# Layer 0 of a four-layer decoder kernel: the context variance and the gate convolution are put ahead of the output weights on TensorE

## The chip, the cores and the metric

The program runs on all 8 cores of one Trainium2 chip. Each core holds the whole of one sequence's inputs, repeats the early layers for its whole sequence, and in the last layers computes only its own 128 tokens of the output; no core talks to another. The metric is the device time of the slowest core, in microseconds. The eight cores run the same instructions on different data, and their traces differ in when transfers land and in the TensorE clock that is granted, so the slowest core decides.

## The reference, cut to what matters

The reference is a decoder of four layers, each with a self-attention-like block, a block over a context of 77 tokens and a feed-forward block, and a layer norm after every one. The change lies in the first block of layer 0 (a gated convolution) and in the context's norm for the block behind it:

```python
def _L0_attn_ref(u, W_in, b_in, short_w, short_b, inner_w, inner_b, W_out, b_out):
    x = jnp.einsum('bld,de->ble', u, W_in) + b_in          # three projections, 128 channels each
    x = jnp.swapaxes(x, 1, 2)
    uc = dw_causal_conv(x, short_w, short_b)               # 3 taps per channel
    q, k, v = (uc[:, :D], uc[:, D:2 * D], uc[:, 2 * D:])
    v = k * v
    v = dw_causal_conv(v, inner_w, inner_b)                # 4 taps per channel
    y = q * v
    return jnp.einsum('bld,de->ble', jnp.swapaxes(y, 1, 2), W_out) + b_out

x = _layernorm(x + _L0_attn_ref(x, ...))
x = _layernorm(x + _L0_xattn_ref(x, ctx_1024, ...))        # norms the context: mean, variance, g2, b2
```

## The kernel before

Channels lie on the 128 partitions, the 512 tokens of a sequence along the free dimension. Every engine has its own list of work, written out by hand in the `build_program` function, in order; the lists are tied together by semaphores that count up. The order of a list is therefore the order of the work on that engine: an instruction whose semaphore is late holds up all that stands behind it.

SyncE's list begins with the transfers: the tokens, then the weights in nine pieces. Piece 0 holds the vectors and the projection weights (`l0a_in`), piece 1 the small matrices (`centre`, `mean`, `ident`), piece 2 the output weights of many blocks (`out_t`), piece 3 the context's key and value weights (`l0x_kv`).

TensorE's list in layer 0, before the change:

- `clock_up_pe` (L378): 8 dummy products of zeros, 128x512 in bf16, while the first weights are on their way.
- `l0a_pe` (L387): the three projections into banks 1, 2 and 0, of keys, values and gate in this order. Each is two recorded matmuls in f32. Between the second and the third stands `ctx_norm_pe` (L498), which needs piece 1.
- `out_pe(pe, 0)` (L456, L458, L345): centres the first output weights. It waits for piece 2.
- `ctx_norm_pe_var` (L502): the context's variance.
- `l0a_gate_pe` (L416): the gate's convolution as three products with diagonal matrices, six recorded matmuls of 128x512. POOL builds the diagonals in `l0a_taps_pool` (L408) from piece 1.
- `ctx_keys_pe` (L542): the context's keys, eight recorded matmuls. It waits for ACT's copies of the centred weights (`out_act`, L465 to L471).
- `l0a_out_pe` (L318, L320): the output projection of the block, both halves of the tokens, followed by the variance for the norm (L230).

ACT's list: `l0a_act` (L423 adds a projection's bias, L426 does the newest tap of the short convolution, L506 and L507 keep the context's square and value), then `ctx_norm_act_rstd` (L511, L512), `out_act` and the norm of the block.

VectorE's list, `l0a_dve`: the four other taps of keys and values (L436), the product of keys and values (L439), the newest tap of the inner convolution with its bias (L440), the context's normalised value (`ctx_normed_dve`, L529, L530), the three other taps (L443), and the product with the gate (L446), which reads the gate's bank 7. Then come the keys (L649) and, once ACT has the reciprocal root, the normalised input of the next block (L301, L302). L301's first instance is where layer 0's first block hands over to the next one, and is used below as a mark.

Of the kernel before, what the change touches and what calls it, by code (L numbers as in the profile page):

```python
# [8 lines left out]
BF16 = mybir.dt.bfloat16  # L9
I32 = mybir.dt.int32  # L10
U8 = mybir.dt.uint8
ALU = mybir.AluOpType
ACT = mybir.ActivationFunctionType
X = mybir.AxisListType.X

B, T, D = 2, 512, 128
P = 128
# [5 lines left out]
ROUND = 1.5 * 2.0 ** 23  # L23

WARM_STEP, WARM_STEPS = 1, 5
WARM_START = 8
NEG = -1e30
PART = 4
HALF = 2 * PART
# [82 lines left out]
def build_program(nc, weights, x_in, core_in, ctx_in, ints, mask_in, out):  # L112
    ctx = ExitStack()
    with ctx:
        sems = {}

        def sig(name):
            if name not in sems:
                sems[name] = ctx.enter_context(nc.semaphore(name))
            return sems[name]  # L120

        def sb(name, shape, dt=F32):
            return ctx.enter_context(nc.sbuf_tensor(name, shape, dt))

        psum = ctx.enter_context(nc.psum_tensor("psum", [P, 8 * 512], F32))
        bank = [psum[:, 512 * i:512 * i + 512] for i in range(8)]
# [3 lines left out]
        def w(name, a=0, b=None):  # L130
            o, n = COL[name]
            return w_sb[:, o + a:o + (n if b is None else b)]

        def vec(name, rows=P):
            o = COL["vec"][0] + VEC[name]
            return w_sb[0:rows, o:o + 1]
# [7 lines left out]
        def loaded(eng, name):  # L144
            if name in dict(LAST_WEIGHTS):
                eng.wait_ge(sig("loaded_last"), 16)
                return
            eng.wait_ge(sig("loaded_w%d" % piece_of(name)), 16)
# [53 lines left out]
        def x_ready(eng, st, layer):  # L202

            if layer == 0:
                eng.wait_ge(sig("loaded_x"), 32)
            elif layer <= 6 and st in batch:
                eng.wait_ge(sig("x_" + st.name), layer)
            else:
                eng.wait_ge(sig("x_late"), layer - 5)
# [106 lines left out]
        def branch_pe(pe, st, parts):  # L316

            nc.tensor.matmul(st.acc, centre, st.x, start=True, stop=False)  # L318
            for n, (lhsT, rhs) in enumerate(parts):
                mm = nc.tensor.matmul(st.acc, lhsT, rhs, start=False, stop=n == len(parts) - 1)  # L320
            mm.then_inc(sig("branch_" + st.name), 1)
# [17 lines left out]
        def chain(eng, name, ins):  # L339
            chained[name] = chained.get(name, 0) + 1  # L340
            ins.then_inc(sig("written_by_" + name), 1)
            eng.wait_ge(sig("written_by_" + name), chained[name])
# [10 lines left out]
        expd = [sb(f"expd{i}", [P, CHUNKS * P]) for i in range(2)]  # L353
# [8 lines left out]
        def a_conv(j):  # L362
            return big[:, 600 * (3 + j):600 * (3 + j) + T]

        a_kv = big[:, 3600:3600 + 3 + T]
        a_inner = big[:, 4200:4200 + T]
# [4 lines left out]
        L0A_ORDER = (1, 2, 0)  # L371

        def clock_up_pe(pe):

            zeros = x_pad[:, 0:P].bitcast(BF16)
            pe.wait_ge(sig("written_by_dve"), 1)
            for _ in range(WARM_START):
                nc.tensor.matmul(bank[4].rearrange("p (n c) -> p n c", n=4), zeros[:, 0:P], zeros[:, 0:P].unsqueeze(1).broadcast_to([P, 4, P]),  # L378
                                 start=True, stop=True)

        def l0a_pe(pe):
            x_ready(pe, batch[0], 0)
            loaded(pe, "l0a_in")
            for i, j in enumerate(L0A_ORDER):
                if i == 2:
                    ctx_norm_pe(pe)
                nc.tensor.matmul(bank[j], w("l0a_in", P * j, P * j + P), x_all, start=True, stop=True).then_inc(sig("l0a_projected"), 1)  # L387

        def l0a_out_pe(pe):
            pe.wait_ge(sig("l0a_convolved"), 5)  # L390
            for st in batch:
                branch_pe(pe, st, [(centred_w("l0a_out"), a_inner[:, st.col:st.col + W])])
            for st in batch:
                norm_pe(pe, st, post_norm(0))
# [15 lines left out]
        def l0a_gate_pe(pe):  # L410

            pe.wait_ge(sig("l0a_gate"), 3)
            pe.wait_ge(sig("filled"), 4)
            pe.wait_ge(sig("l0a_biased"), 5)
            for k in range(3):
                mm = nc.tensor.matmul(bank[7], a_tap(k), a_proj(0)[:, k:k + T], start=k == 0, stop=k == 2)  # L416
            mm.then_inc(sig("l0a_projected"), 1)

        def l0a_act(act):
            loaded(act, "vec")  # L420
            for i, j in enumerate(L0A_ORDER):
# [6 lines left out]
                if i == 1:  # L428
                    ctx_norm_act(act)

        def l0a_dve(dve):
            dve.wait_ge(sig("filled"), 4)
            for i, j in enumerate((1, 2)):
                dve.wait_ge(sig("l0a_biased"), 2 * i + 2)
                for k in (1, 0):
                    nc.vector.scalar_tensor_tensor(a_conv(j), a_proj(j)[:, k:k + T], vec("l0a_sw%d%d" % (j, k)), a_conv(j),  # L436
                                                   ALU.mult, ALU.add).then_inc(sig("l0a_convolved"), 1)
                    dve.wait_ge(sig("l0a_convolved"), 2 * i + 2 - k)
            chain(dve, "dve", nc.vector.tensor_tensor(a_kv[:, 3:3 + T], a_conv(1), a_conv(2), ALU.mult))  # L439
            chain(dve, "dve", nc.vector.tensor_scalar(a_inner, a_kv[:, 3:3 + T], vec("l0a_iw3"), vec("l0a_ib"), ALU.mult, ALU.add))  # L440
            ctx_normed_dve(dve)
            for k in (2, 1, 0):
                chain(dve, "dve", nc.vector.scalar_tensor_tensor(a_inner, a_kv[:, k:k + T], vec("l0a_iw%d" % k), a_inner,  # L443
                                                                 ALU.mult, ALU.add))
            dve.wait_ge(sig("l0a_projected"), 4)
            nc.vector.scalar_tensor_tensor(a_inner, bank[7], vec("l0a_sb0"), a_inner, ALU.add, ALU.mult).then_inc(sig("l0a_convolved"), 1)  # L446
# [15 lines left out]
        def out_act(act, n):  # L462
            b, blocks = OUT_GROUPS[n]
            act.wait_ge(sig("out_centred"), n + 1)
            nc.scalar.activation(out_c[:, P * blocks[0]:P * blocks[-1] + P], bank[b][:, 0:P * len(blocks)], ACT.Copy).then_inc(sig("out_kept"), 1)  # L465
            if n == 0:

                nb = len(OUT_BIASES) - 1
                nc.scalar.activation(bias_c[:, 0:nb], bank[b][:, 3 * P:3 * P + nb], ACT.Copy).then_inc(sig("out_kept"), 1)
                nc.scalar.activation(bias_c[:, nb:nb + 1], bank[b][:, 3 * P + nb:3 * P + nb + 1], ACT.Copy, scale=0.5).then_inc(sig("out_kept"), 1)  # L470
                nc.scalar.activation(value_bias2[:, :], bank[b][0:M, 2 * P:3 * P], ACT.Copy).then_inc(sig("out_kept"), 1)  # L471
# [23 lines left out]
        def ctx_norm_pe(pe):  # L495
            pe.wait_ge(sig("loaded_ctx"), 16)
            loaded(pe, "centre")
            nc.tensor.matmul(bank[6][:, 0:M], centre, ctx_sb, start=True, stop=True).then_inc(sig("ctx_norm_products"), 1)  # L498

        def ctx_norm_pe_var(pe):  # L500
            pe.wait_ge(sig("ctx_norm"), 2)
            nc.tensor.matmul(bank[6][:, 0:M], mean, ctx_s, start=True, stop=True).then_inc(sig("ctx_norm_products"), 1)  # L502
# [6 lines left out]
        def ctx_norm_act_rstd(act):  # L509
            act.wait_ge(sig("ctx_norm_products"), 2)  # L510
            chain(act, "act", nc.scalar.activation(ctx_r, bank[6][:, 0:M], ACT.Ln, bias=vec("eps")))  # L511
            nc.scalar.activation(ctx_r, ctx_r, ACT.Exp, scale=-0.5).then_inc(sig("ctx_norm"), 1)  # L512
# [14 lines left out]
        def ctx_normed_dve(dve):  # L527
            dve.wait_ge(sig("ctx_norm"), 3)
            chain(dve, "dve", nc.vector.scalar_tensor_tensor(ctx_t, ctx_c, vec("l0x_g2"), ctx_r, ALU.mult, ALU.mult))  # L529
            nc.vector.tensor_scalar(by_rep(ctx_n, PART), rep(ctx_t, PART), vec("l0x_b2"), None, ALU.add).then_inc(sig("ctx_ready"), 1)  # L530
# [1906 lines left out]
        @block.tensor  # L2437
        def _(pe):
            clock_up_pe(pe)
            l0a_pe(pe)  # L2440
            out_pe(pe, 0)
            ctx_norm_pe_var(pe)
            l0a_gate_pe(pe)
            ctx_keys_pe(pe)
            l0a_out_pe(pe)
            for f in (l0x_pe, l0f_pe, l1a_pe, l1x_pe, l1f_pe, l2a_pe, l2x_pe, l2f_pe, l3a_pe, l3x_pe, l3f_pe):
                f(pe)

        @block.scalar
        def _(act):  # L2450
            norm_table()
            l0a_act(act)
            ctx_norm_act_rstd(act)
            out_act(act, 0)
            tail_and_pre_act(act, 0, centred_b("l0a_bout"))
            for f in (l0x_act, l0f_act, l1a_act, l1x_act, l1f_act, l2a_act, l2x_act, l2f_act, l3a_act, l3x_act, l3f_act):
                f(act)
# [174 lines left out]
```

## Time and profile before

| | before |
|---|---|
| median of 3 runs | 314.79 us (314.61 to 314.79) |
| the profiled execution | 314.05 us |
| its spans, slowest and fastest core | 312.3 and 309.6 us |
| mean granted TensorE clock, lowest and highest of the cores | 0.984 and 1.000 |
| busy on the slowest core: PE, VectorE, ACT | 90%, 56%, 49% |

The span of a core runs from its first to its last instruction. The profiled execution took 314.05 - 312.3 = 1.75 us more than its slowest core's span. In the views a time is counted from the core's own first instruction. "PEclk" or "clock" is the granted TensorE clock, 1.0 for the upper level (2.4 GHz) and 0.5 for the lower one (1.2 GHz). PE is TensorE, DVE is VectorE, ACT is ScalarE, POOL is GpSimd.

### The profile page before, as it was taken

What the parts mean: (1) busy time and instruction counts of PE and PEld (TensorE: products, weight loads), DVE (VectorE), ACT (ScalarE), POOL (GpSimd) and SP (SyncE); (2) the same over time, 40 slices, a digit from 0 to 9 for tenths busy, and PEclk for the clock granted to TensorE, in tenths of its full rate; (3) what the DMA queues carried; (4) which work ended last, traced back from release to release, by engine and by line L of the source; (5) the groups of instructions that cost most, each with busy time, mean ns of one, the idle gap of its engine ahead of it and who ended that gap; (6) DMA issues with size and microseconds to landing.
All of it is one profiled execution on the core that took longest, in us unless ns stands there. A gap on an engine that the chain in (4) does not pass through costs nothing.

```text
span 312.3 us, 4616 instructions; the slowest of 8 cores (309.6 to 312.3 us)
## 1 busy us (share of the span) xinstructions
PE 282.3 (90%) x1716; PEld 169.7 (54%) x1716; DVE 174.1 (56%) x370; ACT 153.3 (49%) x292; POOL 64.7 (21%) x112
## 2 busy tenths in 40 slices
PE   7797999999999889999988899988987899898987
PEld 2456987755556333343335489733453565455784
DVE  0555655267997577977842587248342217532552
ACT  1524654357544574655653365437742555423422
POOL 2600056942889602221300000000000000000000
PEclk9879999999999999999999999999999999999999
DMA  6998000000000014000000660000000000000000
GB/s 159 304 346 288 2 2 2 1 0 2 0 0 1 0 43 136 11 1 2 2 0 0 206 225 0 2 0 0 2 1 0 2 0 0 3 0 2 0 0 11
DMA packets 3222, 13.71 MB, mean 44 GB/s; under 512 B 768, under 2 KB 1280, under 8 KB 2816
## 3 DMA queue, kind: packets, MB, share of 16 engines
q1 hardware_dynamic: 3200, 13.42, 13.6%
q8 instruction: 14, 0.23, 0.3%
q14 instruction: 8, 0.07, 0.1%
HBM read 12.96 MB, written 0.46 MB: 43 GB/s over the span
## 4 chain that ended last, share of the span: by engine, by line
PE 65%; DVE 15%; ACT 11%; issue 4%; DMA 3%; SPq 1%; POOL 0%; DVEq 0%; ACTq 0%
PE psum L1041 9%; PE psum L850 5%; PE psum L218 4%; PE psum L786 4%; PE psum L1601 3%; DMA w_sb<-in_weights 3%; PE psum L230 3%; PE psum L799 3%; ACT squares L243 2%; PE psum L1548 2%; PE psum L2344 2%; PE psum L1564 2%; PE psum L1570 2%; PE psum L829 2%; PE psum L1553 2%
## 5 line engine op out<-in xcount | busy, mean ns | idle before, releaser
L218 PE MATMUL psum<-ident 128*128 128x512 bf16 x195 | 53.0, 380 | 0.5 <-DVE wide_out L1639 0.5
L1680 DVE TENSOR_REDUCE negmax<-psum 128x2 f32<-128x1024 f32 (+3 forms) x32 | 25.4, 821 | 6.9 <-PE psum L1553 6.7
L1041 PE MATMUL psum<-x_pad,w_sb 128*128 128x512 f32 x64 | 29.3, 595 | 0.0
L218 PEld LDWEIGHTS psum<-ident 128*128 128x128 bf16 x195 | 18.7, 99 | 16.9 <-issue 2.2
L896 DVE TENSOR_REDUCE smax<-psum 128x4 f32<-128x308 f32 x28 | 13.2, 473 | 14.3 <-PE psum L786 14.3
L850 PE MATMUL psum<-vals,probT 128*128 128x27 f32 (+7 forms) x148 | 20.4, 276 | 0.0
L786 PE MATMUL psum<-kheads,qT 128*128 128x308 f32 (+1 forms) x72 | 19.1, 384 | 0.4
L850 PEld LDWEIGHTS psum<-vals,probT 128*128 128x128 f32 (+1 forms) x148 | 18.4, 191 | 1.9 <-issue 1.8
L868 ACT ACTIVATE probT<-psum 128x640 f32<-128x640 f32 (+1 forms) x18 | 10.9, 608 | 14.5 <-PE psum L799 14.4
L874 ACT ACTIVATE expd<-soft 128x616 f32<-128x616 f32 (+1 forms) x18 | 10.8, 602 | 13.4 <-DVE soft L899 13.4
L1041 PEld LDWEIGHTS psum<-x_pad,w_sb 128*128 128x128 f32 x64 | 11.4, 190 | 10.5 <-issue 9.3
L1094 ACT ACTIVATE big<-psum,w_sb 128x512 f32<-128x512 f32 x16 | 10.9, 688 | 9.9 <-PE psum L1041 9.7
L1660 ACT ACTIVATE big<-psum 128x1024 f32<-128x1024 f32 (+1 forms) x12 | 10.6, 883 | 10.0 <-PE psum L1570 10.0
L238 ACT ACTIVATE squares<-psum,bias_c 128x256 f32<-128x256 f32 (+1 forms) x12 | 5.5, 459 | 17.5 <-PE psum L829 8.1
L1130 POOL TENSOR_TENSOR big<-big 128x512 f32<-128x512 f32 x8 | 11.5, 1460 | 11.7 <-DVE big L1123 11.7
L899 DVE TENSOR_TENSOR soft<-psum,smax 128x308 f32<-128x308 f32 x28 | 13.4, 479 | 1.0
L786 PEld LDWEIGHTS psum<-kheads,qT 128*128 128x128 f32 x72 | 11.4, 190 | 4.5 <-DVE soft L899 2.7
L1601 PE MATMUL psum<-big,vals_self 128*32 128x256 f32 (+3 forms) x72 | 11.0, 410 | 2.8 <-DVE joined L1322 1.9
L1123 DVE TENSOR_TENSOR big<-big 128x512 f32<-128x512 f32 x14 | 12.0, 895 | 1.6 <-ACT big L1080 1.6
L230 PE MATMUL psum<-squares,w_sb 128*128 128x256 f32 (+1 forms) x36 | 11.0, 400 | 2.0 <-ACT squares L238 1.3
L1116 DVE SCALAR_TENSOR_TENSOR big<-psum,w_sb,big 128x512 f32<-128x512 f32 x16 | 11.6, 744 | 0.8 <-PE psum L1041 0.6
L799 PE MATMUL psum<-w_sb,expd 128*128 128x128 f32 x74 | 11.2, 274 | 0.7 <-ACT probT L868 0.6
(397 smaller groups left out, 571.1 us busy)
## 6 DMA issues: line engine op xcount, KB each, us to landing
w_sb<-in_weights SPq DMA_DIRECT2D x1, 3264.0 KB, 13.2
w_sb<-in_weights SPq DMA_DIRECT2D x1, 2048.0 KB, 17.1
w_sb<-in_weights SPq DMA_DIRECT2D x1, 1104.0 KB, 20.1
w_sb<-in_weights SPq DMA_DIRECT2D x1, 896.0 KB, 9.6
w_sb<-in_weights SPq DMA_DIRECT2D x1, 832.0 KB, 21.7
w_sb<-in_weights SPq DMA_DIRECT2D x1, 720.0 KB, 22.8
w_sb<-in_weights SPq DMA_DIRECT2D x1, 704.0 KB, 11.0
ints_sb<-in_ints SPq DMA_DIRECT2D x1, 512.0 KB, 11.4
```

The costliest lines, as they stand in the source:

```text
L218: nc.tensor.matmul(bank[b].rearrange("p (n c) -> p n c", n=4), ident16[:, :], ident16[:, :].unsqueeze(1).broadcast_to([P, 4, P]), start=Tr ...
L230: nc.tensor.matmul(st.var, mean, st.sq, start=True, stop=True).then_inc(sig("var_" + st.name), 1)
L786: mm = nc.tensor.matmul(a.scores(v)[:, at:at + M * nh], qT[:, blk, P * t:P * t + P], a.kheads[:, h0:h0 + nh, :], start=True, stop=True)
L799: mm = nc.tensor.transpose(a.turned()[:, P * j:P * j + P], expd[u % 2][:, P * j:P * j + P], ident)
L850: mm = nc.tensor.matmul(a.results(u, hs), probT[u % 2][0:rows, P * j:P * j + P], a.vals[0:rows, half, j, hs[0]:hs[-1] + 1, :].rearrange("p ...
L896: chain(dve, "dve", nc.vector.tensor_reduce(most, sc, X, ALU.max))
L899: nc.vector.tensor_tensor(soft[u % 2][:, PART * M * k:PART * M * (k + 1)].rearrange("p (h m) -> p h m", h=PART), sc, most.unsqueeze(2).bro ...
L1041: nc.tensor.matmul(bank[n], w("l0f_w1", 512 * e + P * blk, 512 * e + P * blk + P), x_all, start=True, stop=True)\
L1116: nc.vector.scalar_tensor_tensor(gated[e % 2][:, j, :], bank[2 * j + 1], vec("l0f_b%d" % (4 * e + L0F_BLOCKS[2 * j + 1])), gate_sig[e % 2] ...
L1123: nc.vector.tensor_tensor(l0f_sum[:, j, :] if e == 0 else gated[e % 2][:, j, :], gated[e % 2][:, j, :], comb_all[e % 2], ALU.mult).then_in ...
L1601: mm = nc.tensor.matmul(bank[b][SLOT * j:SLOT * j + SLOT, first:end], vals_self[:, k, l1a_head(HEADS4 * g + j), :], l1a_exp(2 * g + j // 2 ...
L1680: ins = nc.vector.tensor_reduce(negmax2[n % 2][:, i, :], round_banks("max", step)[:, :, at:at + l1a_len(i)], X, ALU.max, negate=True)
```

## The change

TensorE does the three projections without a break, then the context's mean product, two dummy products (`early_clock_pe`), the context's variance, two more dummies, the gate's convolution, and only then the output weights of `out_pe(pe, 0)`. The start has 10 dummy products in place of 8. ACT takes the newest tap of the inner convolution from VectorE (`l0a_inner_act`, ahead of `out_act`); VectorE waits for it behind the context's norm. The counts of the semaphores follow.

```diff
-WARM_START = 8
+WARM_START = 10
...
+        def early_clock_pe(pe):
+
+            zeros = expd[1][:, 0:P].bitcast(BF16)
+            pe.wait_ge(sig("filled"), 6)
+            for _ in range(2):
+                nc.tensor.matmul(bank[4].rearrange("p (n c) -> p n c", n=4), zeros[:, 0:P], zeros[:, 0:P].unsqueeze(1).broadcast_to([P, 4, P]),
+                                 start=True, stop=True)
+
         def l0a_pe(pe):
             x_ready(pe, batch[0], 0)
             loaded(pe, "l0a_in")
-            for i, j in enumerate(L0A_ORDER):
-                if i == 2:
-                    ctx_norm_pe(pe)
+            for j in L0A_ORDER:
                 nc.tensor.matmul(bank[j], w("l0a_in", P * j, P * j + P), x_all, start=True, stop=True).then_inc(sig("l0a_projected"), 1)
+            ctx_norm_pe(pe)
+            early_clock_pe(pe)
+            ctx_norm_pe_var(pe)
+            early_clock_pe(pe)
+            l0a_gate_pe(pe)
 
         def l0a_out_pe(pe):
-            pe.wait_ge(sig("l0a_convolved"), 5)
+            pe.wait_ge(sig("l0a_convolved"), 6)
...
+        def l0a_inner_act(act):
+            act.wait_ge(sig("l0a_convolved"), 5)
+            nc.scalar.activation(a_inner, a_kv[:, 3:3 + T], ACT.Identity, scale=vec("l0a_iw3"), bias=vec("l0a_ib"))\
+                .then_inc(sig("l0a_biased"), 1)
+
         def l0a_dve(dve):
...
-            chain(dve, "dve", nc.vector.tensor_tensor(a_kv[:, 3:3 + T], a_conv(1), a_conv(2), ALU.mult))
-            chain(dve, "dve", nc.vector.tensor_scalar(a_inner, a_kv[:, 3:3 + T], vec("l0a_iw3"), vec("l0a_ib"), ALU.mult, ALU.add))
+            nc.vector.tensor_tensor(a_kv[:, 3:3 + T], a_conv(1), a_conv(2), ALU.mult).then_inc(sig("l0a_convolved"), 1)
             ctx_normed_dve(dve)
+            dve.wait_ge(sig("l0a_convolved"), 5)
+            dve.wait_ge(sig("l0a_biased"), 6)
...
             clock_up_pe(pe)
             l0a_pe(pe)
             out_pe(pe, 0)
-            ctx_norm_pe_var(pe)
-            l0a_gate_pe(pe)
             ctx_keys_pe(pe)
             l0a_out_pe(pe)
...
             l0a_act(act)
             ctx_norm_act_rstd(act)
+            l0a_inner_act(act)
             out_act(act, 0)
```

## Rows read from the trace of the kernel before

**Rows 1.** The page of core 5: granted clock in 40 equal slices of the span, in tenths.
```profile
PEclk9879999999999999999999999999999999999999
```

**Rows 2.** Spans and mean granted clock of three cores.
```profile
core 0: 312.1 us, clock 0.984
...
core 5: 312.3 us, clock 0.989
core 6: 309.6 us, clock 1.000
```

**Rows 3.** Chain of core 5 in layer 0: start, us, what.
```profile
15.15 4.79 PE psum L416 x6
```

**Rows 4.** Timeline of core 5: start, us, engine, line, operation, count, idle before.
```profile
1.06 3.60 PE L378 MATMUL psum<-x_pad 128*128 128x512 bf16 x8 [1.06 <-DVE x_pad L2462]
...
5.70 3.64 PE L387 MATMUL psum<-x_pad,w_sb 128*128 128x512 f32 x4 [1.05 <-DMA w_sb<-in_weights]
...
12.64 0.69 DVE L439 TENSOR_TENSOR big<-big 128x512 f32<-128x512 f32 x1
12.73 1.22 PE L456 MATMUL psum<-w_sb 128*128 128x128 f32 x4 [2.29 <-DMA w_sb<-in_weights]
...
20.03 0.75 DVE L446 SCALAR_TENSOR_TENSOR big<-psum,w_sb,big 128x512 f32<-128x512 f32 x1 [1.16 <-PE psum L416]
...
25.31 0.48 DVE L301 SCALAR_TENSOR_TENSOR residual<-psum,bias_c,pre_rstd 128x256 f32<-128x256 f32 x1 [3.64 <-ACT pre_rstd L290]
```

**Rows 5.** Stretches of 10 us: busy by engine, clock, DMA; core 5, then core 0.
```profile
10.00:20.00 10.00, 7.71 (x21) 4.45 (x20) 6.58 (x11) 2.87 (x11) 4.11 (x8) 0.66 1.00 336
...
160.00:170.00 10.00, 8.86 (x70) 5.12 (x63) 2.87 (x10) 1.50 (x5) 0.00 (x0) 0.66 0.00 0
```

**Rows 6.** Timeline of core 6, whose clock never fell.
```profile
7.03 1.95 PE L387 MATMUL psum<-x_pad,w_sb 128*128 128x512 f32 x4 [2.38 <-DMA w_sb<-in_weights]
...
8.95 0.81 ACT L426 ACTIVATE big<-big,w_sb 128x512 f32<-128x512 f32 x1
9.33 2.57 POOL L408 TENSOR_SCALAR big<-w_sb 128x128 f32<-128x128 f32 x3 [7.24 <-DMA w_sb<-in_weights]
...
11.32 0.69 ACT L423 ACTIVATE big<-psum,w_sb 128x512 f32<-128x512 f32 x1
...
12.36 0.71 PE L456 MATMUL psum<-w_sb 128*128 128x128 f32 x4 [1.67 <-DMA w_sb<-in_weights]
...
13.04 0.69 DVE L439 TENSOR_TENSOR big<-big 128x512 f32<-128x512 f32 x1
...
13.53 2.78 PE L416 MATMUL psum<-big 128*128 128x512 f32 x6
...
14.26 0.37 ACT L465 ACTIVATE out_c<-psum 128x256 f32<-128x256 f32 x1
...
14.63 0.28 ACT L471 ACTIVATE value_bias<-psum 77x128 f32<-77x128 f32 x1
...
15.09 2.32 DVE L443 SCALAR_TENSOR_TENSOR big<-big,w_sb 128x512 f32<-128x512 f32 x3
...
16.15 1.01 PE L542 MATMUL psum<-big,w_sb 128*128 128x77 f32 x8
...
17.45 0.75 DVE L446 SCALAR_TENSOR_TENSOR big<-psum,w_sb,big 128x512 f32<-128x512 f32 x1
...
18.25 0.70 PE L318 MATMUL psum<-x_pad,w_sb 128*128 128x256 f32 x2 [1.09 <-DVE big L446]
...
22.72 0.48 DVE L301 SCALAR_TENSOR_TENSOR residual<-psum,bias_c,pre_rstd 128x256 f32<-128x256 f32 x1 [3.82 <-ACT pre_rstd L290]
```

**Rows 7.** Timeline of core 0, the same mark.
```profile
22.45 0.48 DVE L301 SCALAR_TENSOR_TENSOR residual<-psum,bias_c,pre_rstd 128x256 f32<-128x256 f32 x1 [3.82 <-ACT pre_rstd L290]
```

**Rows 8.** Timeline of core 3, where the clock fell in the output projection.
```profile
18.62 0.70 PE L318 MATMUL psum<-x_pad,w_sb 128*128 128x256 f32 x2 [1.56 <-DVE big L446]
...
24.57 0.48 DVE L301 SCALAR_TENSOR_TENSOR residual<-psum,bias_c,pre_rstd 128x256 f32<-128x256 f32 x1 [5.30 <-ACT pre_rstd L290]
```

## The prediction

> **What bounds the kernel now.** I read the spans of the cores first, because the slowest core is the metric. Core 5 is the slowest with 312.3 us, core 6 the fastest with 309.6 us, and the order goes with the granted clock: core 6 is the one whose clock never left the upper level (2.4 GHz), core 5 averages 0.989 [rows 2]. Then the page's slices of the clock: on core 5 the only slices below nine tenths lie in the first 25 us, where layer 0's first block runs [rows 1]. The stretches of 10 us put a size on it: 10 to 20 us at 0.66, that is some 6.8 us at the lower level (1.2 GHz) [rows 5].
>
> The timeline of core 5 tells how it got there [rows 4]. PE did its projections (from 5.70), then stood idle for 2.29 us until the output weights landed, and began the four blocks of L456 at 12.73, already at the lower level: 1.22 us, where core 6 takes 0.71 [rows 4, 6]. Behind L456 come the context's variance and the gate's convolution, all in this order because TensorE's list has it so. The gate's six products took 4.98 us against 2.78 us on core 6 [rows 4, 6]. The chain that ended last runs through them with 4.79 us [rows 3]. VectorE stood idle for 1.16 us for them before L446, and L446 came at 20.03 instead of 17.45 [rows 4, 6]. So on core 5 two things stand on the path: work that needs no late weights is queued behind weights that are late, and it then runs at half clock.
>
> On core 6 neither is on the path [rows 6]. The gate's products end at 16.3 and VectorE reaches L446 only at 17.45, straight behind its three taps (L443, 15.09, 2.32 us). There the path is VectorE's own: projection, ACT, taps, L439, the newest tap, the context's norm, three taps, L446.
>
> From L446 to the mark L301 both take the same: 25.31 - 20.03 = 5.28 and 22.72 - 17.45 = 5.27 us [rows 4, 6]. From the mark to the end too: 312.3 - 25.3 = 287.0 on core 5, 309.6 - 22.7 = 286.9 on core 6 [rows 2, 4, 6]. This second equality is the most useful figure here. The 2.6 us between the two marks come through whole: no later transfer swallows them, and what the change takes from the mark it takes from the span. Core 0 is the exception that matters: mark at 22.45, span 312.1, so 289.65 us behind the mark, 2.7 more than the others, and its stretch from 160 to 170 us stands at 0.66 [rows 2, 5, 7]. It lost in a later layer what it had saved in layer 0. The change doesn't touch that place.
>
> **The gate ahead of the output weights.** Its inputs on core 6 are the gate's bias on ACT (11.32 + 0.69 = 12.01) and POOL's diagonals (9.33 + 2.57 = 11.90) [rows 6]. So the gate starts near 12.05 and ends at 12.05 + 2.78 = 14.8. L446 doesn't need it before 17. On core 5, where the clock would now be kept, 4.98 us become 2.78, and the 1.16 us of waiting go. What the move puts later is `out_pe`: on core 6 it and the variance filled 12.36 to 13.53, so at most 1.17 us; now it runs from 14.8 to at most 15.95. Queued behind it are ACT's copies (14.26 to 14.63 + 0.28, 0.65 us in all), then the keys (1.01 us and about 0.2 of weight load), then the output projection: 15.95 + 0.65 + 1.2 = 17.8 [rows 6]. L446 will end at 17.00 + 0.75 = 17.75 (next part). The two arrive together. I cost this at nothing on core 6; up to 0.5 us where the small matrices land later than there. This is the new thing that can come last, so 0 to 0.5 stays in the range. No DMA is issued by any moved step, so the queues of SP and POOL see no change.
>
> **The newest tap on ACT.** Now VectorE ends L439 at 13.73 on core 6, ACT takes it up, and the nearest row for the step is L426, the same kind of instruction on 512 columns: 0.81 us. With two handovers of 0.05 each, VectorE's taps start at 14.64 instead of 15.09: 0.45 earlier [rows 6]. VectorE does the context's norm meanwhile; it needs ACT's reciprocal root, which now no longer stands behind `out_pe`. If ACT were busy when L439 ends, the gain would vanish; but ahead of it stand only the bias (to 12.01) and the two small steps for 77 columns. Mark on core 6: 22.72 - 0.45 = 22.27. The same step on core 0 gives 22.45 - 0.45 = 22.0. On core 5: L439 starts at 12.64, so L443 at 12.64 + 1.60 = 14.24, L446 2.36 later at 16.60, the mark 5.28 later at 21.9. That is 3.4 us earlier than 25.31.
>
> **The dummies.** At the start eight took 3.60 us, ten take 4.4, so they end near 5.45, ahead of the earliest weights seen (5.70): no cost. What they may bring: on core 5 the four recorded projection products took 3.64 us, on core 6 they took 1.95, and L439 came 6.94 us behind the first projection against 6.01 [rows 4, 6]. So 0.93 us for a core whose clock is lifted in time, and nothing for one where it was already lifted. The four early dummies cost 0.22 us each at the upper level, half of a start dummy's 0.45. The first two lie in the wait for ACT's square. The last two run beside ACT's bias and POOL's diagonals, and end near 12.0: hidden. At the lower level they would be 0.9 us together and make the gate 0.45 late, which L446 still doesn't see. Their use is that PE doesn't stand still until the gate.
>
> The Trainium skill (TensorE: Matmul & The Clock Gate, "What's actually happening") says of the start that the same kernel measures anything from 6 to 14 matmuls before the clock rises, and advises not to fit a particular count. This speaks against the 0.93: by it the latest core would keep a slow start in some executions whatever the count is. The trace agrees so far as cores with the same eight dummies differ. Rival 1 below is this, worked out from rows.
>
> **The sum.** Before: slowest span 312.3, the execution 314.05, so 1.75 around it; the median of the runs, 314.79, is 0.74 above the profiled execution, and I carry this difference. After, from the latest mark: 22.3 (core 6, whose weights landed last of the cores read) + 287.0 = 309.3; + 1.75 = 311.05; + 0.74 = 311.8. That holds if no core has a later stretch at the lower level. But core 0 had one: 22.0 + 289.65 = 311.65; + 1.75 + 0.74 = 314.1. Some executions will have such a stretch on one of eight cores and some not, and nothing in the change decides it. I take the value between the two ends, a little nearer to the lower: **312.8 us**, 0.6% below 314.79. Here I chose; the first end alone would say 3.0 us gained, the second 0.7.
>
> **The rivals.** A measurement of this kernel tells 0.2% (0.63 us) from no change: 314.16 to 315.42 is "same".
>
> Rival 1: the start isn't quicker. Then the latest core's mark is 22.3 + 0.9 = 23.2, the lower end 312.7, and the upper end stays, since core 0 started as core 6 did. It shifts the forecast to about 313.3. For it: four cores with the same dummies differ. Half of my forecast's chance is this.
>
> Rival 2: the clock falls again in the thinner work between the gate and the output projection, where PE now has only `out_pe` and the keys, 1.2 + 1.2 us between 14.8 and 17.8. Core 3 shows the price: from L318 to the mark 24.57 - 18.62 = 5.95 us against 22.72 - 18.25 = 4.47 on core 6, so 1.5 us [rows 6, 8]. Then 22.3 + 1.5 + 287.0 + 1.75 + 0.74 = 313.3 us. Against it: the stretch before the change on core 6, from 16.3 to 18.25 with the keys alone, kept its clock.
>
> Rival 3 (no difference): the later stretch falls on the core with the latest mark: 22.3 + 289.65 + 1.75 + 0.74 = 314.4 us. Then the slowest core is made by the later layers, and layer 0 doesn't show.
>
> Rival 4 (slower): the same fall as in rival 2, but it begins ahead of L318 and holds through the norm. It decides once it costs the mark 3.0 us (22.3 to 25.3). Doubling all of the 4.47 us is the upper bound, mark 26.8, and 22.3 + 4.5 + 287.0 + 1.75 + 0.74 = 316.3 us. But part of the 4.47 is ACT's work, which doesn't stretch with PE's clock, and core 3's 1.5 is the nearest row, so the point is hard to reach.
>
> Rival 5 (more): all cores start quickly and no core has a later stretch: 22.0 + 287.0 + 1.75 + 0.74 = 311.5, and less if the latest weights land earlier.
>
> **How the numbers follow.** Forecast with either start, 311.9 to 314.1: 0.62. Rival 2: 0.12. Rival 5: 0.12. Rival 3: 0.09. Rival 4: 0.05. The forecast and rivals 2 and 5 lie under 314.16: faster 0.86. Rival 3 is the same, 0.09, rival 4 slower, 0.05. The range runs from 311.4 (most of rival 5) to 314.3 (the upper end, with a part of rival 3).
>
> **What the changed kernel's profile would show.** Right: no stall of PE for `out_t`; L416 near 12 us with 2.8 us for six; the idle of VectorE before L446 gone on all cores; L443 some 1.6 us behind L439's start; the mark at 21.5 to 22.5 on every core; 287 us behind the mark. Rival 1: projections of 3.6 us for four. Rival 2: a clock of 0.5 around 18 us and more than 4.5 us from L318 to the mark. Rival 3: spans that differ by the stretch behind the mark. Wrong altogether I would be if the keys, behind ACT's copies, ended well after L446, or if the 287 us behind the mark grew.

## The result and the profile after

| | before | changed |
|---|---|---|
| median | 314.68 us (18 runs) | 313.54 us (18 runs) |
| lowest | 313.34 us | 311.93 us |
| spans in the profiled execution | 309.6 to 312.3 us | 308.8 to 310.1 us |

The ratio of the changed kernel to the one before is 0.9952, 95% interval 0.9932 to 0.9971: faster by 0.5%, where 0.6% was forecast. The ratio leaves out disturbed runs, the medians above don't.

Two cores of the changed kernel's profiled execution still have a clock below 1.000; before, seven of eight were below it, core 6 alone was not [rows 2]. The spans and mean clocks of three cores:

```profile
core 0: 309.9 us, clock 0.994
core 1: 310.1 us, clock 0.994
core 2: 309.0 us, clock 1.000
```

Stretches of 10 us of its core 0 (the columns are those of [rows 5], the clock stands third from the end), and then of its core 1:

```profile
10.00:20.00 10.00, 7.96 (x37) 5.18 (x36) 7.80 (x12) 4.61 (x14) 3.98 (x8) 1.00 0.96 322
...
160.00:170.00 10.00, 8.38 (x75) 4.42 (x66) 3.40 (x12) 3.79 (x9) 0.00 (x0) 1.00 0.00 0
280.00:290.00 10.00, 8.60 (x50) 6.34 (x49) 1.03 (x3) 3.03 (x8) 0.00 (x0) 0.83 0.01 2
```

```profile
10.00:20.00 10.00, 8.57 (x40) 5.37 (x38) 7.50 (x11) 4.46 (x14) 4.78 (x9) 1.00 0.99 332
20.00:30.00 10.00, 8.42 (x38) 6.77 (x38) 5.08 (x14) 3.98 (x11) 0.00 (x0) 0.83 0.95 324
```

The 0.66 of 10 to 20 us is gone. What remains is 0.83 in other places: 280 to 290 us on core 0, and 20 to 30 us on core 1, behind the work that was moved. None of the eight gates ran at the lower level.

The timeline of core 0. The lines have moved: the projections are L393, the gate L427, the early dummies L386, the product L439 is L455, ACT's new step L444, the three taps L460, the product with the gate L463, the keys L559.

```profile
1.06 4.08 PE L378 MATMUL psum<-x_pad 128*128 128x512 bf16 x10 [1.06 <-DVE x_pad L2478]
6.74 2.81 PE L393 MATMUL psum<-x_pad,w_sb 128*128 128x512 f32 x6 [1.61 <-DMA w_sb<-in_weights]
...
11.20 0.45 PE L519 MATMUL psum<-big,w_sb 128*128 128x77 f32 x2 [1.04 <-ACT big L524]
11.48 0.59 PE L386 MATMUL psum<-expd 128*128 128x512 bf16 x2
...
11.91 2.77 PE L427 MATMUL psum<-big 128*128 128x512 f32 x6
12.75 0.69 DVE L455 TENSOR_TENSOR big<-big 128x512 f32<-128x512 f32 x1
13.47 0.81 ACT L444 ACTIVATE big<-big,w_sb 128x512 f32<-128x512 f32 x1 [1.16 <-DVE big L455]
14.39 2.33 DVE L460 SCALAR_TENSOR_TENSOR big<-big,w_sb 128x512 f32<-128x512 f32 x3 [0.19 <-ACT big L444]
...
16.27 1.09 PE L559 MATMUL psum<-big,w_sb 128*128 128x77 f32 x8 [0.80 <-issue]
16.75 0.75 DVE L463 SCALAR_TENSOR_TENSOR big<-psum,w_sb,big 128x512 f32<-128x512 f32 x1
17.56 0.70 PE L318 MATMUL psum<-x_pad,w_sb 128*128 128x256 f32 x2 [0.20 <-DVE big L463]
22.03 0.48 DVE L301 SCALAR_TENSOR_TENSOR residual<-psum,bias_c,pre_rstd 128x256 f32<-128x256 f32 x1 [3.77 <-ACT pre_rstd L290]
```

The gate begins at 11.91 with six products in 2.77 us. On core 5 of the kernel before it began at 14.94 and took 4.98:

```profile
14.94 4.98 PE L416 MATMUL psum<-big 128*128 128x512 f32 x6
...
15.92 0.30 DVE L529 SCALAR_TENSOR_TENSOR big<-big,w_sb 128x77 f32<-128x77 f32 x1 [2.00 <-ACT big L512]
```

The second line is VectorE's step of the context's norm, which had waited 2.00 us for ACT's reciprocal root, the result of the variance that was queued behind the output weights. In the changed kernel this step (L546) has no idle time before it on any core, and neither has L463. From L455 to L460 there are 1.64 us on seven cores, forecast 1.60, against 2.05 before [rows 6]; core 5 took 2.37 (last section). The mark L301 comes at 22.03, and over the eight cores at 21.65 to 22.37, where 21.5 to 22.5 was forecast.

On core 1 another thing is last:

```profile
9.60 2.24 POOL L419 TENSOR_SCALAR big<-w_sb 128x128 f32<-128x128 f32 x3 [7.50 <-DMA w_sb<-in_weights]
...
11.89 2.84 PE L427 MATMUL psum<-big 128*128 128x512 f32 x6 [0.36 <-POOL big L419]
...
16.20 0.75 DVE L463 SCALAR_TENSOR_TENSOR big<-psum,w_sb,big 128x512 f32<-128x512 f32 x1
16.32 1.09 PE L559 MATMUL psum<-big,w_sb 128*128 128x77 f32 x8 [0.80 <-ACT value_bias L488]
17.24 0.64 PE L318 MATMUL psum<-x_pad,w_sb 128*128 128x256 f32 x2
```

L463 ends at 16.95, and the output projection begins 0.29 us later, straight behind the keys, with no wait for VectorE. Its chain runs through the small matrices' transfer, POOL's diagonals, the gate, the output weights, ACT's copies and the keys:

```profile
2.57 6.93 DMA w_sb<-in_weights
...
9.60 2.25 POOL big L419 x3
...
11.89 2.84 PE psum L427 x6
...
16.32 1.09 PE psum L559 x8
```

This is so on four of the eight cores (1, 2, 4 and 5).

### The profile page after: what moved, and what is told of

Read it like the earlier page. It is cut to its first block, busy times and chain, and to the rows that moved or that the text cites. A ratio compares the mean times of both kernels' runs of the same rounds, so it can differ in the third digit from the quotient of the medians.

```text
span 310.1 us, 4628 instructions; the slowest of 8 cores (308.8 to 310.1 us)
## 1 busy us (share of the span) xinstructions
PE 281.1 (91%) x1722; PEld 169.2 (55%) x1722; DVE 173.9 (56%) x369; ACT 153.7 (50%) x293; POOL 64.9 (21%) x112
## 4 chain that ended last, share of the span: by engine, by line
PE 65%; DVE 15%; ACT 11%; issue 4%; DMA 2%; POOL 1%; SPq 1%; DVEq 0%; ACTq 0%
PE psum L1058 9%; PE psum L867 5%; PE psum L218 4%; PE psum L803 4%; PE psum L1618 3%; PE psum L230 3%; PE psum L816 3%; DMA w_sb<-in_weights 2%; ACT squares L243 2%; PE psum L1565 2%; PE psum L2361 2%; PE psum L1581 2%; PE psum L1587 2%; PE psum L957 2%; PE psum L846 2%
## 5 line engine op out<-in xcount | busy, mean ns | idle before, releaser
L1738 POOL CAST soft<-negmax 128x8 bf16<-128x8 f32 x8 | 3.8, 479 | 38.2 <-DVE negmax L1697 38.2
## 6 DMA issues: line engine op xcount, KB each, us to landing
w_sb<-in_weights SPq DMA_DIRECT2D x1, 832.0 KB, 22.7
```

## The experiments

A comparison of medians can't tell much here, since the slowest of eight cores is the outcome of eight draws. I therefore also read the spans and mean clocks of all cores in each run of a kernel. In the table, "slowest" is the mean over the runs of the slowest core's span, "at 1.000" the share of core spans whose mean clock was 1.000, "low" the share of runs with a core at 0.985 or less. The kernel before and the changed one are pooled over several sets (88 and 28 runs), the others have 5 to 12 runs each. e1 to e4, e5 to e8, e9 to e11 and e12 ran on four different chips, each time with the kernel before beside them; its slowest span was 312.8, 313.1, 312.9 and 312.7 us there.

| kernel | ratio to before, 95% interval | slowest, us | at 1.000 | low |
|---|---|---|---|---|
| before | 1 | 312.9 | 0.22 | 0.77 |
| changed | 0.9952 (0.9932 to 0.9971), 0.9964 (0.9939 to 0.9989) | 311.6 | 0.53 | 0.29 |
| e1, before again | 1.0000 (0.9975 to 1.0025) | 313.0 | 0.20 | 0.83 |
| e2, order only | 1.0009 (0.9983 to 1.0034) | 313.0 | 0.32 | 0.67 |
| e3, tap only | 0.9998 (0.9972 to 1.0023) | 312.8 | 0.25 | 0.75 |
| e4, dummies only | 0.9976 (0.9948 to 1.0005) | 311.9 | 0.58 | 0.27 |
| e5, start with 8 | 0.9952 (0.9932 to 0.9973) | 311.4 | 0.48 | 0.27 |
| e6, no early dummies | 0.9977 (0.9952 to 1.0003) | 312.4 | 0.32 | 0.58 |
| e7, tap on VectorE | 0.9984 (0.9958 to 1.0010) | 312.5 | 0.32 | 0.36 |
| e8, late dummies too | 0.9938 (0.9916 to 0.9959) | 310.9 | 0.76 | 0 |
| e9, last hole too | 0.9914 (0.9881 to 0.9947) | 309.9 | 0.88 | 0 |
| e12, e9 once more | 0.9920 (0.9901 to 0.9938) | 310.2 | 0.92 | 0 |
| e10, late dummies only | 0.9986 (0.9959 to 1.0013) | 312.4 | 0.27 | 0.27 |

**e1, the kernel before again.** No edit.

> The kernel before, unchanged, to have the spans and clocks of all its cores over many runs. Ratio 1.000 by every theory. My theory of the clock: fewer than a third of the core spans show a mean clock of 1.000, against 82 of 136 for the changed kernel, and cores at 1.000 take 309.5 us (the changed kernel's take 309.1). The median of the slowest core's span would be 312.8 us (changed kernel: 311.7). Rival, that the order and not the clock is what gains: the share of cores at 1.000 is alike in both, and the spans at 1.000 differ by more than 1 us.

Measured: ratio 1.0000, 20% of the spans at 1.000 against 53% for the changed kernel, and at 1.000 the cores take 309.8 us, the changed kernel's 309.0. The rival falls: the shares aren't alike, and at the same mean clock the kernels differ by less than 1 us. The change is worth 0.8 us on cores at 1.000, and 1.3 us in the slowest core. How much of the 1.3 is the clock these figures alone don't tell, the more as a mean clock of 1.000 doesn't exclude projections at the lower level (e12, below); e4 tells more.

**e2, the order alone.** The edit is shown against the changed kernel; VectorE has the newest tap again, as in e7.

```diff
-WARM_START = 10
+WARM_START = 8
...
             ctx_norm_pe(pe)
-            early_clock_pe(pe)
             ctx_norm_pe_var(pe)
-            early_clock_pe(pe)
             l0a_gate_pe(pe)
...
-            l0a_inner_act(act)
             out_act(act, 0)
```

> The changed kernel without its four early dummies, with 8 dummies at the start and with the newest tap on VectorE: the order alone. My theory: the gate no longer waits behind the output weights, so no core waits for it, but PE stands still for some 1.5 us between the projections and the variance and nothing keeps its clock; the mark is at 22.7 us on a core like core 6 and about 1.5 to 2 us later where the clock falls. Ratio 0.998 (0.9965 to 1.000). Rival, order is all: ratio 0.9955, as the whole change. Rival, order is worth nothing without the dummies: ratio 1.000 or above.

Measured: 1.0009. The third case is what happened: the order without the dummies isn't worth anything that can be measured. The timeline of its core 3:

```profile
6.86 2.81 PE L393 MATMUL psum<-x_pad,w_sb 128*128 128x512 f32 x6 [2.21 <-DMA w_sb<-in_weights]
...
11.32 0.45 PE L516 MATMUL psum<-big,w_sb 128*128 128x77 f32 x2 [1.38 <-ACT big L521]
...
11.99 4.51 PE L425 MATMUL psum<-big 128*128 128x512 f32 x6 [0.22 <-ACT big L432]
...
16.34 0.60 PE L470 MATMUL psum<-w_sb 128*128 128x128 f32 x4
...
18.09 1.09 PE L556 MATMUL psum<-big,w_sb 128*128 128x77 f32 x8 [0.80 <-issue]
```

The gate begins 3 us earlier than on core 5 before the change, but PE had stood idle for 1.38 us ahead of the variance, with nothing else but two small products since the projections, and the gate ran at the lower level: 4.51 us in place of 2.8. What was queued behind it was late in turn, the keys at 18.09 where the changed kernel has them at 16.3. Four of the eight cores had a gate of 4.3 to 4.5 us (the expectation of e6, below, says three; it is four). On them the wait for the late weights was turned into a fall of the clock ahead of the gate.

**e3, the tap alone.** `l0a_inner_act` and its counts put into the kernel before.

> The kernel before with the newest tap of the inner convolution on ACT and nothing else. My theory: 0.45 us earlier on a core where the clock is kept, nothing on a core where the gate's products come last; the slowest core is mostly of the second kind, so ratio 0.999 to 1.000. ACT's step has behind it the copies of the output weights, which were already done by then or follow 0.8 us later. Rival, the tap is what gains: ratio 0.996.

Measured: 0.9998, as expected. In its profiled execution two cores had a gate of 5.0 us, and there VectorE waited 1.95 and 2.48 us for the reciprocal root: the earlier tap gains nothing on such a core.

**e4, the dummies alone.** Ten at the start and the four others between the third projection and the output weights.

```diff
+WARM_START = 10
...
             l0a_pe(pe)
+            early_clock_pe(pe)
+            early_clock_pe(pe)
             out_pe(pe, 0)
```

> The kernel before with 10 dummies at the start and four more between the third projection and the output weights, where PE stands still for up to 2.3 us; order and tap as before. My theory, the clock is what cost the slow cores: it stays at the upper level through the gate on most cores, the gate ends at 16.3 and VectorE doesn't wait; ratio 0.997, since only the 0.45 us of the tap are missing. Rival, the order gains and not the clock: ratio 1.000, with the gate still late on VectorE's path.

Measured: 0.9976. The interval reaches just beyond 1, so the ratio alone doesn't settle it. But the six products of the gate took 2.78 us on all eight cores of its profiled execution, and 58% of the spans are at 1.000. Its core 1, in the order of the kernel before:

```profile
10.09 1.03 PE L386 MATMUL psum<-expd 128*128 128x512 bf16 x4
...
11.69 0.71 PE L464 MATMUL psum<-w_sb 128*128 128x128 f32 x4 [0.57 <-DMA w_sb<-in_weights]
...
12.86 2.78 PE L424 MATMUL psum<-big 128*128 128x512 f32 x6
```

PE still waits for the output weights, and on this core it costs nothing: the gate ends at 15.6, and VectorE reaches L454 at 16.86. The dummies keep the clock where the order alone didn't. But they don't do the order's work. On five of the eight cores VectorE still waits 0.30 to 1.04 us for the reciprocal root, and the mark comes at 22.1 to 24.0 us, against 21.65 to 22.37 in the changed kernel. Its core 5, with the mark at 24.0:

```profile
15.74 0.30 DVE L537 SCALAR_TENSOR_TENSOR big<-big,w_sb 128x77 f32<-128x77 f32 x1 [1.04 <-ACT big L520]
```

Its cores at 1.000 take 309.7 us, the changed kernel's 309.0.

**e5, e6 and e7, one part taken out of the changed kernel.** Eight dummies at the start; no early dummies; the newest tap back on VectorE.

> The changed kernel with 8 dummies at the start in place of 10. My theory: some cores do their projections at the lower level again (3.6 us for four products in place of 1.9) and have their mark 0.9 us later, 22.9 to 23.2 us; no core waits for the gate. Ratio to the kernel before 0.9965, one thousandth above the changed kernel's 0.9952, hardly to be told from it. Rival, the number of dummies at the start changes nothing since cores differ by when the clock rises: ratio 0.995.

Measured: 0.9952, the rival's value. Three of its eight cores took 4.1, 5.4 and 5.5 us for the six projection products, where 2.81 is the time at the upper level; with ten at the start two of eight took 4.5 us in the changed kernel's second profiled execution, and none more than 3.63 in its first. Its cores at 1.000 took 309.5 us against 309.0, so the two dummies may bring something on a single core. It doesn't reach the slowest.

> The changed kernel without its four early dummies; order, tap and 10 at the start stay. The order alone gave 1.0009, and on three of its eight cores the clock fell before or in the gate (4.3 to 4.5 us for six products). My theory: the early dummies are what keeps the clock between the projections and the gate; without them the gate takes some 4.5 us on two to four cores, ratio 0.998 to 1.000. Rival, the 10 at the start or the tap make up for it: ratio 0.9955.

Measured: 0.9977, and 32% of the spans at 1.000, as in e2. On two of eight cores the gate took 4.3 and 4.5 us. Five of the other six had slow projections (4.4 to 5.5 us), and PE stood idle for 0.7 to 1.1 us there between the projections and the gate, against 1.6 and 2.8 us on the two that fell; the sixth kept its clock with 1.9. My theory stands, with the ratio at the lower end of its range.

> The changed kernel with the newest tap back on VectorE. My theory: the mark comes 0.45 us later where VectorE is last, and 0 to 0.2 later where the keys are last (four of the changed kernel's eight cores); ratio 0.996, against 0.9952. Rival, the tap on ACT delays ACT's copies and with them the keys, and taking it back gains: ratio 0.994.

Measured: 0.9984, more than the 0.1 to 0.15% that 0.45 us are. The cores at 1.000 took 309.6 us against 309.0. Its profiled execution shows three things beside the 0.45. On cores 4, 5 and 7 the newest tap took 1.05, 1.78 and 1.05 us in place of 0.55, each time beside a memset of POOL (last section). On core 5 the gate took 4.32 us although the early dummies were there, behind an idle time of 1.39 us for the small matrices and one of 0.52 for POOL's diagonals. And on core 4 the clock fell in the output projection, 5.89 us from L318 to the mark, which is rival 2's price. How much of the ratio each is, and how much is chance in 11 runs, stays open. It isn't the chip: e5 and e8 ran on the same one.

**e8, late dummies too.** The forecast's upper end rested on later stretches at the lower level. Seven more dummies in layer 1's self-attention, where PE stands idle near 158.5 and 162 us, and four in layer 3's cross-attention near 280 and 284 us.

```diff
+                if step == 28:
+                    keep_clock_up(pe, 4, 6)
+                if step == weighted_step(3 * PAIRS // 2 - 1):
+                    keep_clock_up(pe, 3, 2)
                 for m in range(3 * PAIRS // 2):
...
-                        keep_clock_up(pe, WARM_STEPS, spare_bank(a.layer))
+                        keep_clock_up(pe, WARM_STEPS + (2 if a.layer == 10 and u == a.units - 1 else 0), spare_bank(a.layer))
...
-                        keep_clock_up(pe, WARM_STEP, 4)
+                        keep_clock_up(pe, WARM_STEP + (2 if a.layer == 10 else 0), 4)
```

> The changed kernel with dummies in later holes too: four and three in layer 1's self-attention near 158.5 and 162 us, where PE stands still for 1.0 and 0.9 us, and two and two more in layer 3's cross-attention near 280 and 284 us. Layer 0 is as in the changed kernel. My theory: what the changed kernel's median lacks to 311.8 us (its quiet executions take 311.9) is lost to falls of the clock in these places, so the slowest core's median span goes from 311.7 to 310.3 us or less, no core shows a fall near 161 or 285 us, and the ratio to the kernel before is 0.991. Rival, the spread of the slowest core comes from elsewhere or the dummies push work back by as much: ratio 0.995 or above.

Measured: 0.9938, between my 0.991 and the rival's 0.995, median 312.48 us. The slowest core's span falls to 310.9 us on the mean, from 311.6, but not to 310.3, and no span out of 88 is at 0.985 or less any more. The stretches near 161 and 285 us are at 1.00 on all eight cores of its profiled execution. Which of the two places gains isn't told apart. The span at 1.000 is 309.1 us, as without the late dummies: they cost nothing. Its core 1 shows what is left:

```profile
20.00:30.00 10.00, 8.42 (x37) 6.73 (x38) 5.01 (x14) 3.99 (x11) 0.00 (x0) 0.83 0.94 314
155.00:165.00 10.00, 9.35 (x98) 3.78 (x97) 4.20 (x11) 4.64 (x6) 0.00 (x0) 1.00 0.00 0
```

**e9 and e12, the last hole of the block too.** Five more dummies where PE waits for the normalised input. The two are one kernel, measured twice.

```diff
             ctx_values_pe(pe, 0)
+            keep_clock_up(pe, 5, 1)
             loaded(pe, "l0x_q")
```

> The changed kernel with the late dummies and five more in the last hole of layer 0's first block, 21.6 to 23.1 us, where PE waits for the normalised input and where core 1 of both the changed kernel and the one with late dummies shows a fall. My theory: that fall goes too, nothing on the path is pushed back since the five take 1.1 of the 1.5 us; the slowest core's mean span 310.4 us against 310.9 with late dummies alone, ratio 0.992. Rival: the hole is part of the path by more than the trace shows, and the five dummies delay the queries: ratio 0.994 or above.

> The kernel with the late dummies and the five in the last hole of layer 0, once more, since its first measurement had six runs: ratio 0.9914 (0.9881 to 0.9947), slowest core's mean span 309.9 us. My theory: ratio 0.992, slowest core's mean span 310.2 us, three of four core spans at a mean clock of 1.000, no core at 0.985 or less. Rival, the first value was a lucky draw and the last hole is worth nothing: 0.994, as with the late dummies alone.

Measured: 0.9914 and 0.9920, medians 311.70 and 311.89 us. The slowest core took 309.9 and 310.2 us, and 79 of 88 spans are at 1.000. On its core 7 the five fit in front of the queries and leave 0.31 us of idle time:

```profile
22.19 1.25 PE L218 MATMUL psum<-ident 128*128 128x512 bf16 x5
...
22.68 0.48 DVE L301 SCALAR_TENSOR_TENSOR residual<-psum,bias_c,pre_rstd 128x256 f32<-128x256 f32 x1 [3.34 <-ACT pre_rstd L290]
...
23.76 1.97 PE L957 MATMUL psum<-residual,w_sb 128*128 128x256 f32 x8 [0.31 <-DVE residual L302]
```

This is the version to keep: 0.8% below the kernel before, 16 dummies more than the changed kernel. The intervals of its ratios overlap with e8's; the mean slowest span tells them apart, 310.05 us over the 11 runs against 310.9. In e12's profiled execution all eight cores have a clock of 1.000. Their spans still differ by 2.1 us, and this difference is made ahead of the mark (21.4 to 23.4 us), by the weights' landing and by projections that take 4.4 to 4.5 us on four cores:

```profile
core 3: 308.3 us, clock 1.000
...
core 6: 310.4 us, clock 1.000
```

**e10, the late dummies alone,** in the kernel before.

> The kernel before with the late dummies alone, layer 0 untouched. My theory: the slowest core's mean span goes from 312.9 to 312.2 us, since no core loses the 2.7 us near 161 us any more, but most still lose 2 to 3 us in layer 0; ratio 0.998, and cores with a mean clock of 0.985 or less become rare. The gains of the two places don't add up in a simple way, because the slowest core takes the worse of the two: 0.9952 x 0.998 = 0.993, against 0.9938 seen for both. Rival: the late places are all that sets the slowest core, ratio 0.995.

Measured: 0.9986, slowest span 312.4 us. By the slowest spans the late dummies are worth 0.5 us without the changed layer 0 and 0.7 with it, the dummies of layer 0 alone 1.0 (e4). In the kernel before both places make the slowest core, layer 0 the more.

**e11, the changed kernel again.**

> The changed kernel once more, on the same chip as the two others: ratio 0.9952 (0.9932 to 0.9971) was measured. My theory: slowest core's mean span 311.6 us, 1.3 less than before; more than half of the core spans at a mean clock of 1.000, against 0.20 to 0.24 before; a core with 0.985 or less in some four of ten runs. It tells whether the 0.9984 of the kernel with the tap on VectorE was the tap's or the chip's: if this run gives 0.998, it was the chip's; if 0.995, the tap's or chance.

Measured: 0.9964 (0.9939 to 0.9989), slowest span 311.6 us, as in the first set. 41% of its spans are at 1.000, where I expected more than half, and a core at 0.985 or less came in one run of eleven, where I expected four of ten. These shares move a good deal between sets. The ratio lies between the two values that were to decide on e7, and this set ran on another chip than e7's.

## Why the prediction was right, and where it wasn't

**What bounds the kernel: right.** The time behind the mark is 286.9 us on the changed kernel's core 2 (309.0 - 22.09), as forecast. It is 287.9 on core 0 with its 0.83 near 285 us, and 288.45 on core 1 with its 0.83 just behind the mark.

**The gate ahead of the output weights: the numbers right, the reasons incomplete.** The gate started at 11.9 to 12.6 and took 2.8 us on every core, forecast 12.05 and 2.78. But the prediction took it that the order keeps the clock ("On core 5, where the clock would now be kept"), and gave the early dummies only a closing sentence. With the order and without the early dummies the gate took 4.3 to 4.5 us on four cores of e2 and two of e6. Over all profiled executions it took over 4 us on 1 of 64 cores with early dummies, and on 16 of 48 without. So the dummies keep the clock, nearly always. Had their price been asked as "what if they weren't there", the 4.5 us gate would have stood in the text.

What the order brings is another thing, which the prediction's reading of core 5 passes over, though its sum has it: besides the 1.16 us for the gate, VectorE stood idle for 2.00 us there until the context's variance had come through behind the output weights (L529, shown above). The forecast of 14.24 for the taps on core 5, in place of 16.55, is mostly this wait taken away. It is gone on all cores of every kernel with the order, and it stays on five of eight with the dummies alone. The ratios say the same less sharply: the order alone 1.0009, the dummies alone 0.9976, all together 0.9952 and 0.9964, with intervals that overlap.

**The keys behind ACT's copies: right in place and size.** Forecast: the two arrive together on core 6, up to 0.5 us late elsewhere. Measured: VectorE still last on core 6 (L318 waited 0.20 for it), the keys last on four cores by 0.3 us.

**The newest tap: right on core 6, the price incomplete.** Mark on core 6 forecast 22.27, measured 22.31. But the newest tap on VectorE was priced by core 6 alone, where it takes 0.55 us; on cores 1 and 2 of the kernel before it took 1.04, beside a memset of POOL (last section).

**The dummies at the start: the bound was right, the hope wasn't borne out.** The prediction allowed 0.93 us or nothing. In the time of the slowest core e5 shows nothing that can be measured. The Trainium skill (TensorE: Matmul & The Clock Gate, "What's actually happening") says that the count of slow matmuls at the start varies from run to run, and these runs agree: with ten dummies none, one, two, two, three, four and five of eight cores took more than 4.3 us for the six projection products, in the seven profiled executions that have them in this order. So the forecast's half for rival 1 was well placed, and its mark of 23.2 came in e12, at 22.6 to 23.4 on the four cores concerned. That ten dummies cost nothing isn't quite shown: on core 5 of the changed kernel the projections began at 5.30 with no idle time behind the dummies.

**The sum: the last choice was mis-sized.** The two ends were 311.8 and 314.1 us. The first was good: the changed kernel's lowest time is 311.93, and 311.7 to 311.9 is the median once most of the remaining falls are taken away (e9, e12). The forecast lay "a little nearer to the lower" end, at 312.8. The measured median is 313.5, three quarters of the way up. The mis-sized term is the share of executions with a fall that the change doesn't touch: the prediction has "some will, some not", and not one of the 28 had all eight cores at 1.000. In 8 of them a core was at 0.985 or less, and they took 314.5 us on the mean, near the upper end. The other 20 took 312.9, which is 1.1 above the lower end, through shorter falls, for which the sum had no term: core spans at 0.994 are 0.7 us longer than those at 1.000, those at 0.989 and 0.995 some 2 us, and those at 0.984 3.4 us. The forecast gain was 2.0 us, the measured ratio is 1.5 us of 314.7, and the second set gives 1.1.

**The rivals.** Rival 2 (a fall between the gate and the output projection) didn't come in the changed kernel's two profiled executions, though it did in e7's. In its place the clock fell 5 us further on, in PE's wait for the block's norm, which no rival named: on core 1 PE is idle from 21.2 to 22.7 us, the eight products behind it (L957) take 3.65 us against 1.97 on core 5, and the mark isn't touched by it. Rival 3's mechanism, a later stretch on whichever core, fits the upper half of the measured times; e8's late dummies take the low clocks away and gain. Where the clock fell in the runs without a profile isn't shown.

## What to carry to other kernels

Price a dummy by what happens without it, and an order by what the engine then does in the hole that it opens: the gate's early start was worth nothing while the clock fell ahead of it. Look also for every engine that waits behind the late weights: here VectorE waited for the variance as well as for the gate, and only the order ended that. On eight cores read every core's span and clock over many runs, for the metric is the worst of eight draws, and a fall on one core in eight can decide an execution. Once the largest hole is filled, the next ones set the time, so look for all of them at once: here the holes in layers 1 and 3 and the next one in the same block gave another 0.3 to 0.5%.

## What the runs showed that was not expected

VectorE's addition of the context's bias (L547, 0.38 us on core 0 of the changed kernel) took 0.73 us on cores 1, 2 and 4 and 1.47 us on core 5. Each time a memset of POOL (L698) lay beside it. Core 5:

```profile
12.78 0.29 DVE L546 SCALAR_TENSOR_TENSOR big<-big,w_sb 128x77 f32<-128x77 f32 x1
12.89 0.81 ACT L444 ACTIVATE big<-big,w_sb 128x512 f32<-128x512 f32 x1 [0.73 <-DVE big L455]
13.11 1.47 DVE L547 TENSOR_SCALAR big<-big,w_sb 128x308 f32<-128x308 f32 x1
13.14 1.23 POOL L698 MEMSET vals<- 128x1360 f32 x1
...
14.49 2.34 DVE L460 SCALAR_TENSOR_TENSOR big<-big,w_sb 128x512 f32<-128x512 f32 x3
```

L547 ended 0.2 us after the memset, as if it had stood still while POOL wrote. On core 5 ACT's step was done at 13.70, and the taps began 0.8 us later, where core 1 took 0.11. By moving the context's norm ahead of the wait for the output weights, the change had put it beside POOL's memsets. Before the change the newest tap stood beside them: L440 took 1.04 us on cores 1 and 2 of the kernel before, and 0.55 on the others. So the change took one such collision away as it made the other. In e7, with the tap back on VectorE, core 5 shows it at its largest:

```profile
11.78 1.78 DVE L456 TENSOR_SCALAR big<-big,w_sb 128x512 f32<-128x512 f32 x1
...
12.03 1.23 POOL L697 MEMSET vals<- 128x1360 f32 x1
```

The parts add up to a standstill: 0.25 us ahead of the memset, its 1.23 us, and 0.30 us behind it are 1.78, and 0.25 + 0.30 is the usual 0.55. The Trainium skill (SBUF — State Buffer, "SBUF: two separate sides") says that the two engines share a pair of ports, which an instruction of GpSimd or one of VectorE in a two-port mode holds for its whole length once it has started first, the other waiting. The trace agrees that one waits for the other, with 1.47 us for 0.38, and that not every instruction of VectorE does: the product L455 kept its 0.69 us beside the memset on core 1. It differs on who waits: the tap's record began 0.25 us ahead of the memset's, and it was the tap that stood still; POOL's recorded times are rough. The stall of L547 cost the mark little here, since the keys were last on core 5. No kernel with the memset elsewhere was tried, and neither was one with the keys behind the output projection.
